# A metaformer layer on one core: the middle units of the convolution and the first sweep of the scan, written out in place of loops on the engines

## The chip, the core and the metric

The kernel runs on one core of one Trainium2 chip. What counts is the time of one execution on the device, in microseconds, as the median of several runs. Engines are named as in the profile: PE is TensorE, DVE is VectorE, ACT is ScalarE, POOL is GpSimd, SP is SyncE, which issues all transfers here. PEld is PE's loading of weights.

## What is computed

Of the reference, cut to what matters (`x` is 16 x 128 x 64 x 64, float32; `g_pos`, `g_neg` are three sets of 3 x 3 kernels for 128 channels):

```python
def conv(x):
    v = dac(x)                            # clip, round to 8 bits
    fv = patches(v) + 0.1 * patches(v) ** 3
    outs = [einsum('bctfyx,ocyx->btfo', fv, g_pos[i] - g_neg[i]) for i in range(3)]
    mem_out = adc(outs[-1])               # scale, round, clip
    for i, bit in enumerate(reversed(range(3))):
        mem_out = mem_out + adc(outs[i]) * 2.0 ** bit
    return mem_out * output_factor + bias

def ffn(x):                               # tokens: 16 x 4096 x 128
    Wx = x @ W.T
    Wx = (Wx - mean(Wx)) * rsqrt(var(Wx) + 1e-5) * gamma + beta
    step: yt = sigmoid(wx_t + yt @ V.T)   # a scan over the 4096 tokens
    return all yt

x = x + conv(layernorm over channels(x))
t = tokens(x);  t = t + ffn(layernorm(t))
```

## The kernel before

The work has two stages. The first is the convolution with all that goes before the scan, in 32 units of half an image (`UNITS`). A unit takes two slabs of x through normalisation and rounding (`std_x`, `normalise`, `dac`), a cubic and a transform along one direction (POOL's `transform`, split into a high and a low float16 part), 162 matmuls of 128 x 128 weights with 512 columns (`component`, L2618, in the groups `m0` to `m5`), rounding and summing of three sets (`round_y0`, `difference_12`, `sum_1`), the residual, the product with W and its statistics (`transpose_t`, `times_w`, `transpose_w`, `stats_t`, `bn_tile`). The order of all this is written out by hand for each engine. Units 0 to 3 and 24 to 31 have an order of their own; in between all units have the same order, `step(U)`, which reaches to neighbours with `U.at(n)`. For POOL, ACT, DVE and PE the helper `loop` (L267) makes of it a loop on the engine: `Fori(0, LOOPS)` with 5 passes, the body four units long, so units 4 to 23. A count that a semaphore is waited for then lies in a register (`Unit.count`). SP's part of those units (L411) is written out already.

The second stage, class `Scan`, is the recurrence. The 4096 tokens of 16 images are split into 32 chunks that run side by side (K = 32), so 128 steps are left, after 12 steps of warm-up. A step runs four groups of images in turn: PE multiplies the last y with V (L3510), DVE adds scale x wx (L3442), ACT takes the sigmoid (L3409); the next step's PE waits for ACT. Eight steps are a window, four windows a round (`RING`), four rounds a sweep (`ROUNDS`). For each window SP loads wx and t (2048 KB each, `load_wx`, L3295, and `load_t`, L3299), POOL adds y to t in place, in two halves (L3387), and SP stores the sum to `out` (`store`, L3312). There are four slots for t: `load_t` for the next round must wait until the store of the same slot has landed (L3331, L3333), and SP issues in order, so what stands behind that wait waits as well. ACT may not begin a window before POOL has added the one two before it (L3418). The last two wx windows of the last round (`kept`) serve the warm-up too and stay on the chip, and the first round's wx and the first window of t are loaded while the convolution ends.

In the scan, too, the rounds are loops on the engines: ACT has all four rounds in one (`rounds`, L3264), DVE three and the fourth written out (`wx_rounds`, L3459), POOL three and the fourth (L3391), PE the first written out and three in a loop (L3522), SP two in a loop (L3337) and the rest written out. SP's loads and stores in the loop take their addresses from registers. After the sweep DVE looks whether the chunks' starts have settled; if not (`if_again`, L3268), further sweeps follow, as a loop over v. With the inputs here the first sweep is enough.

```python
        def loop(eng, step):
            with eng.Fori(0, LOOPS) as i:
                for n in range(LOOP0, LOOP0 + 4):
                    step(Unit(n, i))
```

Of the kernel before, what the change touches and what calls it, by code (L numbers as in the profile page):

```python
# [18 lines left out]
RING = 4  # L19
# [60 lines left out]
def phase1(nc, x, x_tok, g_pos, g_neg, bias, input_factor, output_factor, w_ffn_t, v_t, gamma, beta,  # L80
# [21 lines left out]
    with ctx:  # L102
# [162 lines left out]
        LOOP0, LOOPS = 4, 5  # L265

        def loop(eng, step):  # L267
            with eng.Fori(0, LOOPS) as i:
                for n in range(LOOP0, LOOP0 + 4):
                    step(Unit(n, i))  # L270

        def x_tok_of(u, h):

# [2922 lines left out]
class Scan:  # L3196


    def __init__(self, nc, stack, out, windows, affine, banks, ident, wx_buf):
# [6 lines left out]
        ROUNDS = STEPS // (WIN * RING)  # L3206
# [41 lines left out]
        def steps_before(v, r, u):  # L3248
            return (v * ROUNDS + r) * (RING * WIN) + WARM_STEPS + u * WIN
# [12 lines left out]
            return bank[:, 0:GI * K].rearrange("p (b k) -> p b k", k=K)  # L3262

        def rounds(eng, v, do_round):  # L3264
            with eng.Fori(0, ROUNDS) as r:
                do_round(v, r)

        def if_again(eng, sweep, after=None):  # L3268

# [18 lines left out]
        def sync(sp):  # L3288
            def window(view, s, u):
                if isinstance(s, int):  # L3290
                    return view[s, u].rearrange("c b n -> c (b n)")
                return view[bass.ds(s, 1), u].rearrange("a c b n -> (a c) (b n)")

            def load_wx(s, u):
                sp.dma_start(wx_w[u][:, :, :, :].rearrange("c b j k -> c (b j k)"), window(windows.dram["wx"], s, u))\  # L3295
                    .then_inc(wx_in[u], 16)

            def load_t(s, u):
                sp.dma_start(t_w[u].rearrange("c b j k -> c (b j k)"), window(windows.dram["t"], s, u))\  # L3299
                    .then_inc(t_in[u], 16)  # L3300

            def z_used(v, r, u):

                for g in range(GROUPS):
                    sp.wait_ge(z_ready[g], steps_before(v, r, u) + WIN)

            def store(v, r, u):

                sp.wait_ge(added, windows_before(v, r, u) + 1 + ADDED_CREDIT)
                w = r * RING + u  # L3310
                dst = out[w] if isinstance(r, int) else out[bass.ds(w, 1)].rearrange("a c n -> (a c) n")
                sp.dma_start(dst, t_w[u].rearrange("c b j k -> c (b j k)")).then_inc(stored[u], 16)  # L3312

            def store_last(v):

                for half in range(2):
                    sp.wait_ge(added_late, v * GROUPS + 2 * half + 2)
                    imgs = slice(half * IMAGES // 2, (half + 1) * IMAGES // 2)
                    sp.dma_start(out[ROUNDS * RING - 1].rearrange("c (b n) -> c b n", b=IMAGES)[:, imgs],
                                 t_w[RING - 1].rearrange("c b j k -> c b (j k)")[:, imgs])\  # L3320
                        .then_inc(stored_last if half else stored[RING - 1], 16)

            def round_and_loads(v, r, wx_slots):

                for u in range(RING):
                    if u < wx_slots:
                        z_used(v, r, u)
                        load_wx(r + 1, u)
                    store(v, r, u)
                    if u:  # L3330
                        sp.wait_ge(stored[u - 1], (v * ROUNDS + r + 1) * 16)  # L3331
                        load_t(r + 1, u - 1)
                sp.wait_ge(stored[RING - 1], (v * ROUNDS + r + 1) * 16)  # L3333
                load_t(r + 1, RING - 1)

            def sweep(v):
                with sp.Fori(0, ROUNDS - 2) as r:  # L3337
                    round_and_loads(v, r, RING)
                round_and_loads(v, ROUNDS - 2, KEPT_FROM)
                for u in range(RING - 1):  # L3340
                    store(v, ROUNDS - 1, u)
                store_last(v)

            for u in range(RING):
                if not wx_extra[u]:
                    load_wx(0, u)
                if not t_extra[u]:
                    load_t(0, u)
            sweep(0)

            def all_stored(sweeps):
                for u in range(RING):
                    sp.wait_ge(stored[u], sweeps * ROUNDS * 16)
                sp.wait_ge(stored_last, sweeps * 16)

            all_stored(1)

            def again_sweep(v):

                for u in range(RING):  # L3360
                    sp.wait_ge(stored[u], v * (ROUNDS * 16))
                for u in range(RING):
                    load_wx(0, u)
                    if u == RING - 1:
                        sp.wait_ge(stored_last, v * 16)
                    load_t(0, u)
                sweep(v)

            def again_sweeps():
                all_stored(K)  # L3370

            if_again(sp, again_sweep, again_sweeps)

        def gpsimd(pool):
            pool.sem_inc(added, ADDED_CREDIT)

            def do_round(v, r):
                for u in range(RING):
                    pool.wait_ge(t_in[u], (v * ROUNDS + r + 1) * 16 + t_extra[u])

                    last_window = isinstance(r, int) and r == ROUNDS - 1 and u == RING - 1
                    for first, end in ((0, WIN // 2), (WIN // 2, WIN - 2 if last_window else WIN)):
                        for g in range(GROUPS):
                            pool.wait_ge(y_ready[g], steps_before(v, r, u) + end)
                        steps = slice(first, end)
                        tt, yy = t_w[u][:, :, steps, :], y_w[:, u % 2, :, steps, :]
                        last = nc.gpsimd.tensor_tensor(tt, tt, yy, ALU.add)  # L3387
                    last.then_inc(added, 1)

            def sweep(v):  # L3390
                with pool.Fori(0, ROUNDS - 1) as r:  # L3391
                    do_round(v, r)
                do_round(v, ROUNDS - 1)


            for g in range(GROUPS):
                pool.wait_ge(y_ready[g], WARM_STEPS)
            nc.gpsimd.tensor_copy(ends[:, :, :], last_y).then_inc(ends_copied, 1)
            sweep(0)
            if_again(pool, sweep)  # L3400
# [30 lines left out]
        def vector(dve):  # L3431
# [24 lines left out]
                window(wx_w[u], steps_before(v, r, u))  # L3456

            def wx_rounds(v):
                with dve.Fori(0, ROUNDS - 1) as r:  # L3459
                    for u in range(RING):  # L3460
                        do_window(v, r, u)
                for u in range(KEPT_FROM):
                    do_window(v, ROUNDS - 1, u)
                for n in range(WARM):
# [25 lines left out]
        def tensor(pe):  # L3490
# [24 lines left out]

            def do_round(v, r):
                for u in range(RING):
                    window(u % 2, steps_before(v, r, u), 0, isinstance(r, int) and u == 0)

            def sweep(v):  # L3520
                do_round(v, 0)
                with pe.Fori(1, ROUNDS) as r:  # L3522
                    do_round(v, r)

            sweep(0)

# [53 lines left out]
```

## Time and profile before

| | us |
|---|---|
| median of 3 runs | 1756.69 (1756.57 to 1757.05) |
| the profiled execution | 1755.01 |
| span of its instructions | 1753.2 |
| PE busy in the span | 1612.4 (92%) |
| DVE busy | 1416.5 (81%) |
| POOL busy | 1320.5 (75%) |
| ACT busy | 1256.1 (72%) |

All durations below come from the profiled execution; the median stands 1.68 us over it. Busy times count neither waits nor register operations nor jumps. The matmul loop of the convolution takes the span up to about 1500 us, the scan runs from about 1513 to 1743 us. In the views of the trace, a piece "issue" in the chain of waits is time in which an engine waited for nothing that the profile shows, and the brackets of the timeline give how long the engine was idle before the row, and what ended it.

### The profile page before, as it was taken

The numbers are of one execution on the slowest core, as the hardware profiler recorded it, in microseconds if no ns is written. First come the engines' busy times: TensorE is split into PE (matmuls) and PEld (weight loads), VectorE is DVE, ScalarE is ACT, GpSimd is POOL, SyncE is SP. The second block draws the span as 40 slices with busy tenths as digits, with TensorE's granted clock in tenths as the row PEclk, the third lists the DMA queues.
The fourth block names the chain that finished last, engine by engine and source line by source line (L and its number), as shares of the span: only waits on it lengthen the run. The fifth ranks groups of instructions, "written<-read, shape, count | busy, mean of one in ns | idle before, by whom it ended". The sixth has DMA issues, their size and how long they took to land.

```text
span 1753.2 us, 31772 instructions
## 1 busy us (share of the span) xinstructions
PE 1612.4 (92%) x8880; PEld 952.9 (54%) x8880; DVE 1416.5 (81%) x4029; ACT 1256.1 (72%) x2826; POOL 1320.5 (75%) x914
## 2 busy tenths in 40 slices
PE   1389999999999999999999999999999999798895
PEld 0134555555555555555555555554555555687774
DVE  8789987888788878887888788888787666797785
ACT  5476887777777777777777777777776555697785
POOL 5659988888888888888888888877788612076656
PEclk9999999999999999999999999999999999898997
DMA  4012343232323222222223222232222136879998
GB/s 156 1 62 83 97 131 99 97 97 88 103 95 102 87 98 97 98 96 97 97 97 98 97 97 97 97 108 85 97 73 85 61 105 244 341 288 407 414 391 333
DMA packets 95566, 240.78 MB, mean 137 GB/s; under 512 B 5776, under 2 KB 72464, under 8 KB 88848
## 3 DMA queue, kind: packets, MB, share of 16 engines
q1 hardware_dynamic: 95376, 238.57, 37.8%
q8 instruction: 79, 1.29, 0.3%
q14 instruction: 111, 0.91, 0.2%
HBM read 137.63 MB, written 100.66 MB: 136 GB/s over the span
## 4 chain that ended last, share of the span: by engine, by line
PE 83%; issue 6%; DVE 5%; ACT 3%; POOL 2%; DMA 0%; DVEq 0%; ACTq 0%; SPq 0%; POOLq 0%
PE bank L2618 60%; PE bank L3510 9%; PE bank L2599 6%; PE bank L2587 3%; PE bank L2606 3%; PE bank L2568 1%; ACT arena L764 1%; DVE st_x L1569 1%; POOL arena L3387 1%; DVE arena L1679 0%; DVE nm_x L1588 0%; ACT side L3409 0%; POOL arena L504 0%; DVE st_t L1704 0%; POOL arena L575 0%
## 5 line engine op out<-in xcount | busy, mean ns | idle before, releaser
L2618 PE MATMUL bank<-arena,side 128*128 128x512 f16 x2592 | 601.5, 385 | 38.4 <-DVE side L1558 28.5
L2618 PE MATMUL bank<-side 128*128 128x512 f16 x2592 | 598.1, 383 | 4.3 <-ACT arena L831 3.1
L2618 PEld LDWEIGHTS bank<-arena,side 128*128 128x128 f16 x2592 | 252.4, 98 | 324.6 <-issue 37.6
L2618 PEld LDWEIGHTS bank<-side 128*128 128x128 f16 x2592 | 252.2, 98 | 284.5 <-ACT arena L831 3.6
L581 POOL TENSOR_TENSOR arena<-arena 128x1024 f32<-128x1024 f32 x62 | 148.7, 2406 | 124.8 <-ACT arena L854 124.7
L867 ACT ACTIVATE arena<-bank,rs_t 128x128 f32<-128x128 f32 x512 | 146.0, 373 | 108.6 <-issue 51.3
L3510 PE MATMUL bank<-side,vt 128*128 128x128 f32 x1112 | 195.8, 327 | 26.1 <-ACT side L3409 23.6
L764 ACT ACTIVATE arena<-arena,nm_x,rk_x 128x128 int16<-128x128 f32 x512 | 203.7, 492 | 10.1 <-DVE nm_x L1588 6.4
L3409 ACT ACTIVATE side<-z,shift 128x128 f32<-128x128 f32 x560 | 187.7, 395 | 31.9 <-DVE z L3442 19.3
L3510 PEld LDWEIGHTS bank<-side,vt 128*128 128x128 f32 x1112 | 171.1, 200 | 50.8 <-ACT side L3409 33.6
L3387 POOL TENSOR_TENSOR arena<-arena,side 128x2048 f32<-128x2048 f32 (+1 forms) x32 | 142.5, 4464 | 62.1 <-ACT side L3409 47.2
L537 POOL TENSOR_TENSOR arena<-arena 128x896 f32<-128x896 f32 (+1 forms) x58 | 179.8, 3099 | 4.3 <-DVE arena L1604 4.3
L575 POOL TENSOR_TENSOR side<-arena,side 128x448 f16<-128x448 f32 (+1 forms) x96 | 122.7, 1303 | 61.0 <-ACT side L805 60.9
L1704 DVE BATCH_NORM_STATS2 st_t<-bank 128x6 f32<-128x128 f32 x512 | 113.6, 284 | 65.6 <-PE bank L2587 64.8
L575 POOL TENSOR_TENSOR arena<-arena 128x448 f16<-128x448 f32 (+1 forms) x96 | 123.9, 1314 | 40.4 <-ACT arena L805 40.1
L3442 DVE SCALAR_TENSOR_TENSOR z<-arena,scale,bank 128x128 f32<-128x128 f32 x368 | 116.4, 347 | 38.0 <-issue 16.3
L2599 PEld LDWEIGHTS bank<-wct,arena 128*128 128x128 f32 x1024 | 134.3, 194 | 21.1 <-issue 3.0
L2599 PE MATMUL bank<-wct,arena 128*128 128x128 f32 x1024 | 136.6, 277 | 2.4 <-ACT arena L867 2.4
L876 ACT ACTIVATE arena<-bank 128x512 f32<-128x512 f32 x128 | 77.1, 602 | 62.2 <-PE bank L2606 59.6
L1679 DVE TENSOR_SCALAR arena<-arena 128x2048 int16<-128x2048 int16 x96 | 104.8, 1094 | 20.0 <-ACT arena L837 10.5
L844 ACT ACTIVATE arena<-arena,cs_col 128x1024 int16<-128x1024 f32 x96 | 110.8, 1154 | 2.1 <-DVE arena L1664 2.0
L1569 DVE BATCH_NORM_STATS2 st_x<-arena 128x6 f32<-128x128 f32 x512 | 104.6, 276 | 3.2 <-DMA arena<-in_x_tok 3.2
(132 smaller groups left out, 2704.3 us busy)
## 6 DMA issues: line engine op xcount, KB each, us to landing
arena<-in_x_tok SPq DMA_DIRECT2D x64, 512.0 KB, 3.5
arena<-in_x SPq DMA_DIRECT2D x64, 512.0 KB, 4.7
t_scratch<-arena SPq DMA_DIRECT2D x64, 512.0 KB, 3.3
wx_scratch<-arena SPq DMA_DIRECT2D x64, 512.0 KB, 2.9
arena<-t_scratch SPq DMA_DIRECT2D x15, 2048.0 KB, 14.6
out<-arena SPq DMA_DIRECT2D x15, 2048.0 KB, 19.4
arena<-wx_scratch SPq DMA_DIRECT2D x6, 2048.0 KB, 15.4
side<-wx_scratch SPq DMA_DIRECT2D x4, 2048.0 KB, 20.9
```

The source lines that it names most:

```text
L537: nc.gpsimd.tensor_tensor(D[:, 0:n * 4 * K], wide[:, first + 2 * K:first + 2 * K + n * 4 * K], wide[:, first:first + n * 4 * K], ALU.subtr ...
L575: nc.gpsimd.tensor_tensor(L[u.image][there], F[here], H[u.image][there], ALU.subtract)\
L581: nc.gpsimd.tensor_tensor(t_buf[:, h, :], t_buf[:, h, :], x_buf[:, h, :], ALU.add)\
L764: last = nc.scalar.activation(q[:, tile_cols(k)], x_tok_of(u, h)[:, tile_cols(k)], ACT.Identity, bias=nm_x[:, h, k:k + 1], scale=rk_x[:, h ...
L867: last = nc.scalar.activation(wn[:, t, k, :], w_bank(u, t)[:, tile_cols(k)], ACT.Copy, scale=rs_t[:, 2 * h + t, k:k + 1])
L1569: last = nc.vector.bn_stats(st_x[:, h, k, :], x_tok_of(u, h)[:, tile_cols(k)])
L2599: last = nc.tensor.matmul(w_bank(u, t)[:, tile_cols(k)], t_cols(h, t, k), wct[:, :], start=True, stop=True)
L2618: ins = nc.tensor.matmul(by_k(bank[u.pair(k)][:, :]), weights[:, c, g, tap, :], data, start=first and n == 0, stop=n == 3 * TAPS - 1, skip ...
L3387: last = nc.gpsimd.tensor_tensor(tt, tt, yy, ALU.add)
L3409: nc.scalar.activation(y_w[:, slot, g * GI:(g + 1) * GI, jj, :], z[:, g, jj % 2, :, :], ACT.Sigmoid, bias=shift[:, 0:1]).then_inc(y_ready[ ...
L3442: nc.vector.scalar_tensor_tensor(out=z[:, g, jj % 2, :, :], in0=wx[:, g * GI:(g + 1) * GI, jj, :], scalar=scale[:, 0:1], in1=cols(zp[g][jj ...
L3510: nc.tensor.matmul(cols(zp[g][jj % 2]), vt[:, :], prev_y(slot, jj, g), start=True, stop=True)\
```

## The change

Every loop over units and rounds of the first sweep becomes a Python loop, so that each engine gets its instructions written out one after the other, with waits for constants. The further sweeps (v in a register) keep their loops. The number and order of the working instructions are the same.

```diff
--- before.py
+++ after.py
@@ -265,9 +265,8 @@
         LOOP0, LOOPS = 4, 5
 
         def loop(eng, step):
-            with eng.Fori(0, LOOPS) as i:
-                for n in range(LOOP0, LOOP0 + 4):
-                    step(Unit(n, i))
+            for n in range(LOOP0, LOOP0 + 4 * LOOPS):
+                step(Unit(n))
 
         def x_tok_of(u, h):
 
@@ -3262,8 +3261,13 @@
             return bank[:, 0:GI * K].rearrange("p (b k) -> p b k", k=K)
 
         def rounds(eng, v, do_round):
-            with eng.Fori(0, ROUNDS) as r:
-                do_round(v, r)
+
+            if isinstance(v, int):
+                for r in range(ROUNDS):
+                    do_round(v, r)
+            else:
+                with eng.Fori(0, ROUNDS) as r:
+                    do_round(v, r)
 
         def if_again(eng, sweep, after=None):
 
@@ -3334,8 +3338,12 @@
                 load_t(r + 1, RING - 1)
 
             def sweep(v):
-                with sp.Fori(0, ROUNDS - 2) as r:
-                    round_and_loads(v, r, RING)
+                if isinstance(v, int):
+                    for r in range(ROUNDS - 2):
+                        round_and_loads(v, r, RING)
+                else:
+                    with sp.Fori(0, ROUNDS - 2) as r:
+                        round_and_loads(v, r, RING)
                 round_and_loads(v, ROUNDS - 2, KEPT_FROM)
                 for u in range(RING - 1):
                     store(v, ROUNDS - 1, u)
@@ -3388,8 +3396,12 @@
                     last.then_inc(added, 1)
 
             def sweep(v):
-                with pool.Fori(0, ROUNDS - 1) as r:
-                    do_round(v, r)
+                if isinstance(v, int):
+                    for r in range(ROUNDS - 1):
+                        do_round(v, r)
+                else:
+                    with pool.Fori(0, ROUNDS - 1) as r:
+                        do_round(v, r)
                 do_round(v, ROUNDS - 1)
 
 
@@ -3456,9 +3468,14 @@
                 window(wx_w[u], steps_before(v, r, u))
 
             def wx_rounds(v):
-                with dve.Fori(0, ROUNDS - 1) as r:
-                    for u in range(RING):
-                        do_window(v, r, u)
+                if isinstance(v, int):
+                    for r in range(ROUNDS - 1):
+                        for u in range(RING):
+                            do_window(v, r, u)
+                else:
+                    with dve.Fori(0, ROUNDS - 1) as r:
+                        for u in range(RING):
+                            do_window(v, r, u)
                 for u in range(KEPT_FROM):
                     do_window(v, ROUNDS - 1, u)
                 for n in range(WARM):
@@ -3515,12 +3532,16 @@
 
             def do_round(v, r):
                 for u in range(RING):
-                    window(u % 2, steps_before(v, r, u), 0, isinstance(r, int) and u == 0)
+                    window(u % 2, steps_before(v, r, u), 0, isinstance(r, int) and r == 0 and u == 0)
 
             def sweep(v):
                 do_round(v, 0)
-                with pe.Fori(1, ROUNDS) as r:
-                    do_round(v, r)
+                if isinstance(v, int):
+                    for r in range(1, ROUNDS):
+                        do_round(v, r)
+                else:
+                    with pe.Fori(1, ROUNDS) as r:
+                        do_round(v, r)
 
             sweep(0)
 
```

What it does to the order of instructions is shown at two places on DVE; the code after the change stands one line higher up to L3260 and some lines lower from there on. The first place is the turn of the unit loop. Before, the body of four units ends so (L1724 is `bn_tile`, the statistics of Wx; L268 the loop):

```order
L1718 RECIPROCAL rs_t<-sd_t 128x4
L1713 BN_AGGR mv_t<-st_t 128x2 x4
L1629 REGISTER_ALU
L1631 SCALAR_TENSOR_TENSOR bank<-arena,bank 128x512
L1724 ISA
L1724 BN_STATS bn_sums<-arena 128x6
L268 REGISTER_ALU
L268 COMPARE_AND_BRANCH
```

and begins so, with `difference_12` (L1637):

```order
L268 UNCONDITIONAL_BRANCH
L268 ISA
L1637 TENSOR_TENSOR bank<-arena,bank 128x512
L259 REGISTER_ALU
L1654 SCALAR_TENSOR_TENSOR arena<-bank,arena 128x16x32
L259 REGISTER_ALU
L1645 SCALAR_TENSOR_TENSOR arena<-arena,bank 128x512
L1672 SCALAR_TENSOR_TENSOR bank<-arena,bank 128x512
```

Now the same place, at the end of each unit, reads:

```order
L1717 RECIPROCAL rs_t<-sd_t 128x4
L1712 BN_AGGR mv_t<-st_t 128x2 x4
L1630 SCALAR_TENSOR_TENSOR bank<-arena,bank 128x512
L1723 BN_STATS bn_sums<-arena 128x6
L1636 TENSOR_TENSOR bank<-arena,bank 128x512
L1653 SCALAR_TENSOR_TENSOR arena<-bank,arena 128x16x32
L1644 SCALAR_TENSOR_TENSOR arena<-arena,bank 128x512
L1671 SCALAR_TENSOR_TENSOR bank<-arena,bank 128x512
```

The jump and the register operations between the working instructions are gone, and the order of the rest is the same. The second place is the beginning of the scan's first round on DVE. Before (L3442 is the step's addition, L3459 the loop over rounds; `arena` and `side` are where the wx windows lie):

```order
L3442 SCALAR_TENSOR_TENSOR z<-arena,scale,bank 128x128 x48
L3459 UNCONDITIONAL_BRANCH
L3459 ISA
L3438 ISA
L3441 REGISTER_ALU
L3442 SCALAR_TENSOR_TENSOR z<-arena,scale,bank 128x128 x4
L3438 REGISTER_ALU
L3441 REGISTER_ALU
L3442 SCALAR_TENSOR_TENSOR z<-arena,scale,bank 128x128 x4
```

Now:

```order
L2537 TENSOR_TENSOR shift<-beta_col,shift 128x1
L3454 SCALAR_TENSOR_TENSOR z<-arena,scale,bank 128x128 x112
L3454 SCALAR_TENSOR_TENSOR z<-side,scale,bank 128x128 x64
L3454 SCALAR_TENSOR_TENSOR z<-arena,scale,bank 128x128 x64
L3454 SCALAR_TENSOR_TENSOR z<-side,scale,bank 128x128 x64
L3454 SCALAR_TENSOR_TENSOR z<-arena,scale,bank 128x128 x64
L3454 SCALAR_TENSOR_TENSOR z<-side,scale,bank 128x128 x64
L3454 SCALAR_TENSOR_TENSOR z<-arena,scale,bank 128x128 x128
L3489 TENSOR_TENSOR arena<-arena,side 128x4x64 x4
```

The 560 additions of warm-up and sweep stand in one piece, without a jump and without a register operation for each step.

## Rows read from the trace of the kernel before

**Rows 1.** The page, its first lines: span, busy us, share, instructions.

```profile
span 1753.2 us, 31772 instructions
...
PE 1612.4 (92%) x8880; PEld 952.9 (54%) x8880; DVE 1416.5 (81%) x4029; ACT 1256.1 (72%) x2826; POOL 1320.5 (75%) x914
```

**Rows 2.** Chain of waits, unit loop: start us, us, what.

```profile
254.22 5.95 PE bank L2618 x27
...
421.11 2.99 issue
...
430.35 5.95 PE bank L2618 x27
...
473.99 5.95 PE bank L2618 x27
...
561.25 5.95 PE bank L2618 x27
...
606.47 5.95 PE bank L2618 x27
...
958.72 5.95 PE bank L2618 x27
```

**Rows 3.** Busy time by engine, second pass: stretch, length, busy us, PE clock, DMA, GB/s.

```profile
421.00:597.00 176.00, 174.77 (x969) 97.01 (x967) 144.94 (x425) 130.07 (x281) 152.06 (x113) 1.00 0.29 97
```

**Rows 4.** Timeline at the first turn: start us, us, engine, instruction, [idle before].

```profile
422.41 1.14 ACT L867 ACTIVATE arena<-bank,rs_t 128x128 f32<-128x128 f32 x4 [1.29 <-issue]
...
424.30 0.70 DVE L1637 TENSOR_TENSOR bank<-arena,bank 128x512 f32<-128x512 f32 x1 [3.19 <-issue]
...
429.72 0.63 PE L2606 MATMUL bank<-ident,arena 128*128 128x128 f32 x4 [0.93 <-DVE st_t L1704]
```

**Rows 5.** Chain of waits, scan, first three rounds.

```profile
1535.30 39.90 PE bank L3510 x234
...
1577.78 6.32 issue
...
1587.29 1.79 issue
...
1631.20 5.74 issue
...
1640.12 2.06 issue
```

**Rows 6.** Busy time by engine, scan (last three columns: PE clock, DMA share, GB/s).

```profile
1600.00:1640.00 40.00, 34.12 (x199) 29.66 (x198) 31.50 (x100) 33.19 (x100) 30.97 (x7) 0.94 1.00 408
...
1660.00:1670.00 10.00, 10.00 (x61) 8.78 (x61) 9.15 (x30) 9.46 (x30) 5.91 (x2) 1.00 0.62 235
...
1715.00:1735.00 20.00, 19.63 (x113) 17.09 (x112) 18.58 (x58) 19.63 (x58) 19.32 (x5) 0.95 0.94 367
```

**Rows 7.** Waits of SP's queue, 1545 to 1745 us: us in total, times, longest.

```profile
SPq L3299 <- DMA out<-arena: 111.1, 10, 19.2
```

**Rows 8.** Timeline of the scan, from 1636 us: store, loads, POOL, ACT, DVE.

```profile
1636.66 0.36 SPq L3312 DMA_DIRECT2D out<-arena  x1
...
1651.67 15.74 SPq L3299 DMA_DIRECT2D arena<-t_scratch  x2
...
1703.59 8.97 POOL L3387 TENSOR_TENSOR arena<-arena,side 128x2048 f32<-128x2048 f32 x2 [13.33 <-DMA arena<-t_scratch]
...
1712.67 1.28 ACT L3409 ACTIVATE side<-z,shift 128x128 f32<-128x128 f32 x4 [6.72 <-POOL arena L3387]
...
1713.96 21.06 DVE L3442 SCALAR_TENSOR_TENSOR z<-arena,scale,bank 128x128 f32<-128x128 f32 x60 [7.08 <-PE bank L3510]
```

**Rows 9.** DMA queues, code packets (q8 PE's): 1545 to 1620, 1630 to 1647, 1647 to 1745 us.

```profile
q8 instruction: 4, 0.07, 0.3%
...
q14 instruction: 4, 0.03, 0.5%
...
q14 instruction: 4, 0.03, 0.1%
```

## The prediction

> **What bounds the kernel now.** I first read the busy lines of the page: TensorE (PE) is busy 92% of the span [rows 1]. An average says nothing of where a loop turns round, so the second view is the chain of waits, for the loop over units 4 to 23. Its recurring piece of 27 matmuls is a ruler. From 430.35 to 473.99 us is one unit, 43.64 us, and from 430.35 to 561.25 are three, 43.63 us each [rows 2]. From 561.25 to 606.47, across the turn of the loop, it is 45.22 us [rows 2]. So each turn costs 1.59 us, and the starts of the piece a pass apart say the same: 176.13 and 176.12 us for the first two passes, and 704.50 us from the first of five (254.22) to the last (958.72) [rows 2]. In a whole pass of 176 us PE is busy 174.77 us [rows 3]: away from the turn there is nothing to gain on PE, and what the other engines do is hidden behind it.
>
> The third view is the timeline at a turn. At 421.11 us VectorE (DVE) has a piece "issue" of 2.99 us in the chain [rows 2]; the timeline shows that DVE stood 3.19 us before `difference_12` (L1637), ScalarE (ACT) 1.29 us before `w_normalise` (L867), both for no wait that the profile knows, and that PE then stood 0.93 us for DVE's statistics of t (L1704) [rows 4]. That is the price of a jump back: the engine has to fetch the code there. PE pays it at second hand.
>
> The fourth view is the chain of waits in the scan. Two turns stand in it, each in two pieces: 6.32 and 1.79 us at 1577.78 and 1587.29 us, 5.74 and 2.06 us at 1631.20 and 1640.12 us, 15.91 us together [rows 5]. At the third turn (about 1684 us, on ACT and PE alone) no such piece stands. Whoever stopped here would take the 15.91 us as won.
>
> The fifth view is the busy table with its DMA share. While the scan computes, the DMA engines are full: 1.00 from 1600 to 1640 us and 0.94 from 1715 to 1735 us, and only from 1660 to 1670 us 0.62 [rows 6]. SyncE (SP) waits 111.1 us for stores of `out` to land before it may reuse their slots for t [rows 7]. In the timeline the same is seen from the other end: GpSimd (POOL) stands 13.33 us for a window of t, and ACT then 6.72 us for POOL [rows 8]. So in the scan's second half the engines, although they lost 15.91 us at the turns, still arrive before their data. **The convolution is bound by PE, the scan by its transfers.**
>
> **The change, part by part.**
>
> *Turns of the unit loop.* Four are removed (five passes). Each costs 1.59 us by the ruler; over all four, 704.50 us for 16 units [rows 2] against 16 x 43.635 = 698.16 us. Gain: 6.3 us, all on PE's path. Nothing takes it back later: units two to four of a pass repeat to 0.01 us, so the units after the loop begin from the same state, only earlier.
>
> *Entry and exit of the unit loop.* A jump goes at the entry on each engine. Within 5 us of either the chain has no piece "issue" like that at a turn; I take 0, and the bound is one turn, 0 to 1.6 us.
>
> *Register operations.* Each engine loses the ones that set the counts of its waits. On PE they are hidden: it is busy 174.77 of 176 us [rows 3]. In the scan DVE is no faster where its code is written out already: its last 60 instructions, 15 steps of four groups, take 21.06 us, 1.40 us a step [rows 8], and in its loop a step, eight matmul records, takes 39.90/234 x 8 = 1.36 us [rows 5]. 0.
>
> *SP's loop in the scan, with addresses in registers.* One turn goes. SP waits for stores 111.1 us in ten waits [rows 7]; what it saves before such a wait is waited there. 0.
>
> *Turns of the scan.* Here the two ends are far apart. If the engines set the pace, 15.91 us go. If the transfers do, only idle time of the DMA engines can be won: (1 - 0.62) x 10 = 3.8 us and (1 - 0.94) x 20 = 1.2 us, together 5.0 us [rows 6]. Why they idle is in the timeline: the store issued at 1636.66 us lets go of its slot only at 1667.4 us (the second of the two loads that begin at 1651.67 us), and SP, which stands behind it, has by then nothing else in the queue [rows 8]. A transfer of 2 MB is over when the slowest of 16 DMA engines is, and code is fetched over DMA too. In the 17 us round the second turn four packets of 8 KB were fetched, as many as in the 98 us after it [rows 9]. A turn thus burdens some DMA engine with extra packets just when they are full, and the store before 1667 us was the latest of all. Straight code needs one fetch a page, well spaced; at this rate (four in 98 us) half the packets vanish. I take half of the 5.0 us: 2.5 us; the ends are 0 (something else makes that engine late) and 5.0 us.
>
> One thing is added. PE's queue of code packets shows four in the 75 us from 1545 us and none at all in the 115 us from 1630 us (no such row in the windows that cover them) [rows 9], while PE ran the scan's loop to its end: the body of that loop stayed with PE. Written out, PE fetches on: at four in 75 us, about 7 packets of 16 KB more. They are why I do not take the whole 5.0 us. In the Trainium skill, Runtime: NRT & Kernel Launch, section on instruction fetch mechanics, instruction memory is a FIFO that is refilled in order and no cache; by that PE would have fetched its body again in each round, writing it out would add no packets, and the whole 5.0 us could be taken: 11.3 us in all, 1745.4 us. The trace disagrees (none in 115 us), and I go by it.
>
> **Sum.** 6.3 + 2.5 = 8.8 us. The profiled execution took 1755.01 us (span 1753.2 us [rows 1] and 1.8 us around it): 1746.2 us. The median of the three runs lies 1.68 us above that execution, so for a median: **1747.9 us**.
>
> **The rivals.**
>
> *The scan gives nothing.* PE's added packets make another DMA engine the late one, and the idle time stays. 1756.7 - 6.3 = 1750.4 us. For it: the DMA share of 1.00 before the gap [rows 6]. Against: the burst of packets at the turn is gone.
>
> *The engines set the pace in the scan.* Then all 15.91 us go: 1756.7 - 6.3 - 15.9 = 1734.5 us. For it: the chain names these pieces and no DMA from 1577 to 1684 us. Against: the share of 1.00, and POOL's 13.33 us for t after both turns were already lost [rows 8]; without the turns that wait only grows.
>
> *The added code packets cost what the turns gave.* A store is not over before its slowest engine, and 16 KB at a sixteenth of 408 GB/s [rows 6] take an engine 0.64 us: seven packets on one engine 4.5 us, 1756.7 - 6.3 + 4.5 = 1754.9 us, no difference that can be told. For it: the empty stretch of PE's queue [rows 9]. Against: the packets that go.
>
> *Slower: PE waits for its pages under full DMA queues.* Place: the scan from its second round. Price: what a fetch cost when it came too late there, 5.74 to 6.32 us [rows 5], 7 times, some 42 us on the path from step to step. Of it the 15.9 us of the turns and the 6.3 us of the convolution come off: about 20 us slower, 1776.5 us. It decides from the point at which a page lasts shorter than its fetch. A page of 16 KB lasts about 75/4 = 19 us here. Against: four such packets fell in 1545 to 1620 us, and the piece of 39.90 us from 1535.30 us has no stall in it [rows 5, 9].
>
> **How the numbers follow.** Forecast (6.3 us and 1 to 5 us from the scan) 0.60; the scan gives nothing 0.22; engines set the pace 0.07; gain given back 0.06; slower 0.05. A measurement of this kernel tells 0.2%, 3.5 us, from no change. Faster by more: 0.60 + 0.22 + 0.07 = 0.89; within: 0.06; slower: 0.05. The range takes in the first two with the bounds of their terms: at the high end nothing from the scan and 1.1 us of the 6.3 lost among the units after the loop, 1751.5 us; at the low end 5.0 us from the scan and 1.6 us for entry and exit, 1743.8 us, and 0.8 us for the scatter between executions: 1743.0 us. It leaves out 0.18.
>
> **What would show it.** The ruler of 27 matmuls should run through at 43.63 us, units 4 to 23, with no piece "issue" of 3 us in DVE's row. In the scan the pieces of 6 and 2 us should be gone, and waits of POOL for t and of ACT for POOL should be longer and begin earlier; the DMA share should be 1.00 throughout, with the 0.62 filled up. PE's queue should show code packets up to the end. I am wrong in the scan if ACT and POOL don't wait for t although the turns are gone, or if the last store lands over 5 us earlier against the scan's first load; wrong in the convolution if a unit takes other than 43.63 us.

## The result and the profile after

The change takes 1742.75 us as the median of four runs (1741.58 to 1744.44), the kernel before beside it 1756.63 (1754.68 to 1757.05): ratio 0.9921 (95% interval 0.9909 to 0.9933). So 13.9 us went, where 8.8 were forecast, and 1742.75 lies just under the range. The profiled executions, 1755.01 and 1741.58 us, differ by 13.4 us, and their traces tell where it went.

The page's first lines after, to be read beside [rows 1]:

```profile
span 1739.7 us, 30401 instructions
...
PE 1609.6 (93%) x8880; PEld 952.6 (55%) x8880; DVE 1426.5 (82%) x4029; ACT 1253.1 (72%) x2826; POOL 1318.2 (76%) x914
```

The working instructions are the same in number; the 1371 that are missing are the loops' jumps, register operations and the like.

The chain of waits after, units 4 to 23, the ruler of [rows 2] (start us, us, what):

```profile
253.52 5.95 PE bank L2617 x27
...
428.06 5.95 PE bank L2617 x27
...
558.97 5.95 PE bank L2617 x27
...
602.60 5.95 PE bank L2617 x27
...
951.68 5.95 PE bank L2617 x27
```

From 558.97 to 602.60 us, where the turn stood, is 43.63 us now, as long as a unit inside a pass. Sixteen units take 951.68 - 253.52 = 698.16 us where they took 704.50 [rows 2]: 6.34 us. No piece "issue" of 3 us is left. That unit 4 begins 0.70 us earlier than before is scatter: e1 below, with the same unit code as the change, begins it at 255.34 us, 1.8 us later, and e2, which leaves the unit loop as it was, at 255.46 us, 1.2 us later than the kernel before.

The scan, from its first load to the end of the span, took 1753.2 - 1545.47 = 207.7 us before and takes 1739.7 - 1538.16 = 201.5 us after: **6.2 us, where the forecast had 2.5 and an upper end of 5.0.** "First load" means the first that `load_wx` issues in the rounds; the windows that are loaded ahead of it (until 1519 us in the kernel before) do not count. It is in these rows of the timeline, before and after; the other end is the span above:

```profile
1545.47 0.35 SPq L3295 DMA_DIRECT2D arena<-wx_scratch  x1
...
1538.16 0.33 SPq L3299 DMA_DIRECT2D arena<-wx_scratch  x1
```

The busy table after, at the same distances from that load as [rows 6] (columns: stretch, length, busy us of PE, PEld, DVE, ACT, POOL, PE clock, DMA share, GB/s), then the tail from 1727.7 us to the end, and the whole scan:

```profile
1592.70:1632.70 40.00, 39.59 (x234) 34.23 (x233) 35.53 (x118) 37.30 (x117) 25.98 (x7) 1.00 1.00 416
1652.70:1662.70 10.00, 8.20 (x45) 7.53 (x45) 6.56 (x20) 8.14 (x24) 4.38 (x2) 0.83 0.99 403
1707.70:1727.70 20.00, 14.13 (x84) 12.10 (x82) 14.42 (x47) 14.28 (x44) 18.19 (x5) 0.97 0.99 395
...
1727.70:1739.70 12.00, 0.58 (x2) 0.09 (x2) 2.06 (x6) 0.00 (x0) 0.00 (x0) 0.50 0.54 223
...
1538.00:1740.00 202.00, 167.23 (x960) 145.19 (x959) 152.77 (x489) 158.43 (x482) 137.88 (x31) 0.92 0.97 396
```

The 0.62 [rows 6] has become 0.99, and 0.94 has become 0.99. The same table before, for the tail of the scan, which the prediction did not read, and for the whole of it:

```profile
1735.00:1753.20 18.20, 0.58 (x2) 0.09 (x2) 3.15 (x9) 0.44 (x2) 4.65 (x2) 0.57 0.64 265
...
1545.00:1753.00 208.00, 168.08 (x962) 146.13 (x961) 154.72 (x489) 160.76 (x482) 137.98 (x31) 0.90 0.94 384
```

Over the whole scan the DMA engines idled 0.06 x 208 = 12.5 us before and idle 0.03 x 202 = 6.1 us after; the difference, 6.4 us, is the gain within the rounding. So it is the idle time of the transfers that went, as the forecast had it, but more of it. By stretch: the two of [rows 6] idled 3.8 and 1.2 us and now idle 0.1 and 0.2 us, 4.7 us less; the tail idled 0.36 x 18.2 = 6.6 us and still idles 0.46 x 12.0 = 5.5 us, 1.1 us less.

The waits in the scan after (us in total, times, longest), beside [rows 7] and [rows 8]:

```profile
SPq L3303 <- DMA out<-arena: 115.4, 10, 18.4
...
POOL arena L3395 <- DMA arena<-t_scratch: 27.0, 5, 12.9
...
ACT side L3421 <- POOL arena L3395: 10.8, 3, 5.4
...
DVE z L3454 <- DMA arena<-wx_scratch: 5.7, 1, 5.7
```

POOL now waits for t five times instead of twice (14.9 us before), ACT for POOL three times instead of once, and DVE for wx: all engines arrive earlier and wait for the transfers. The code packets after, PE's (q8) and the others' (q14), 1639.7 to 1737.7 us, for [rows 9]:

```profile
q8 instruction: 6, 0.10, 0.4%
q14 instruction: 7, 0.06, 0.2%
```

PE fetches to the end now, as forecast. But the q14 packets in this stretch are seven, against four in the stretch of [rows 9] that answers to it. Three of the seven belong to the scan's end, from 195 us behind the first load on; before, the packets there come 201 us behind it and more, past 1745 us. Four against four: straight code did not halve the packets there, and still the gap is gone.

### The profile page after: what moved, and what is told of

Same layout as the page of the kernel before. It is cut to its first block, busy times and chain, and to the rows that moved or that the text cites. A ratio compares the mean times of both kernels' runs of the same rounds, so it can differ in the third digit from the quotient of the medians.

```text
span 1739.7 us, 30401 instructions
## 1 busy us (share of the span) xinstructions
PE 1609.6 (93%) x8880; PEld 952.6 (55%) x8880; DVE 1426.5 (82%) x4029; ACT 1253.1 (72%) x2826; POOL 1318.2 (76%) x914
## 4 chain that ended last, share of the span: by engine, by line
PE 85%; issue 5%; DVE 4%; ACT 3%; POOL 2%; DMA 1%; DVEq 0%; ACTq 0%; SPq 0%; POOLq 0%
PE bank L2617 63%; PE bank L3527 8%; PE bank L2598 6%; PE bank L2605 3%; PE bank L2586 3%; PE bank L2567 1%; POOL arena L3395 1%; DMA arena<-wx_scratch 1%; ACT arena L763 1%; ACT side L3421 1%; DVE st_x L1568 0%; DVE nm_x L1587 0%; POOL arena L503 0%; DVE arena L1678 0%; POOL arena L574 0%
```

## The experiments

All runs are compared with the kernel before on the same chip, 1757.32, 1757.52 and 1757.61 us in the three sets. "Scan" is the time from its first load to the end of the span in the profiled execution; "q14" counts the code packets of all engines but PE from 9.5 us ahead of that load to the end of the profile. Where a kernel gets instructions that do no work, they write a small buffer, `idle`, that is new in it; the cuts of the edits below leave that out.

| run | median us | ratio (95%) | scan us | q14 |
|---|---|---|---|---|
| before | 1756.63 | 1 | 207.7 | 24 |
| the change | 1742.75 | 0.9921 (0.9909 to 0.9933) | 201.5 | 19 |
| e1 unit loop only | 1740.36 | 0.9901 (0.9887 to 0.9915) | 199.2 | 12 |
| e2 scan only | 1750.47 | 0.9958 (0.9946 to 0.9970) | 201.9 | 20 |
| e3 unit loop and DVE's scan | 1743.30 | 0.9919 (0.9906 to 0.9932) | 201.5 | 16 |
| e4 change, DVE held | 1742.24 | 0.9917 (0.9905 to 0.9929) | 201.4 | 19 |
| e5 before, +60 | 1744.42 | 0.9921 (0.9907 to 0.9935) | 199.9 | 13 |
| e6 unit loop only, +95 | 1750.66 | 0.9960 (0.9946 to 0.9973) | 208.4 | 23 |
| e7 change, more DVE code | 1745.82 | 0.9935 (0.9921 to 0.9948) | 207.6 | 23 |
| e8 change, DVE's loop kept | 1740.44 | 0.9908 (0.9893 to 0.9923) | 198.7 | 15 |
| e9 before, +128 | 1756.71 | 0.9996 (0.9987 to 1.0005) | 209.1 | 24 |
| e10 before, +100 | 1744.58 | 0.9920 (0.9906 to 0.9933) | 199.0 | 14 |
| e11 unit loop only, +128 | 1740.87 | 0.9908 (0.9893 to 0.9923) | 200.1 | 12 |

### The two halves apart: e1, e2, e3

e1 takes the first hunk of the change alone and leaves every loop of the scan; e2 takes all others; e3 is e1 with DVE's loop of the scan written out too.

```diff
-            with eng.Fori(0, LOOPS) as i:
-                for n in range(LOOP0, LOOP0 + 4):
-                    step(Unit(n, i))
+            for n in range(LOOP0, LOOP0 + 4 * LOOPS):
+                step(Unit(n))
```

> Only the unit loop is written out; all loops of the scan are kept. Theory (the convolution gained 6.3 us at four turns, the scan about 6 us by itself, the two add): 1749.5 to 1750.8 us, and the scan as long as before, about 208 us from its first wx load to the end of the span. Rival (what the convolution gained is larger, because the units after the loop, 24 to 31, also gained, and the scan little): 1746 us or less.

> Only the scan's first sweep is written out; the unit loop is kept. Theory: the scan's part alone, about 6.2 us less than before, 1750.0 to 1751.0 us, with 201 to 202 us from the scan's first wx load to the end of the span. Rival (the scan gains only the 2.5 us of the forecast, the rest of the gain lay elsewhere): 1754 us.

> Unit loop written out, and of the scan DVE's loop alone; ACT, PE, POOL and SP keep theirs there. Theory (the DMA engine that carries DVE's code is the late one; its packets at the turns are what cost): as fast as the whole change, 1742 to 1744 us. Rival 1 (the turns of all engines count, DVE's about a fourth): 1748 us. Rival 2 (the code packets that the written-out PE adds cost as forecast, 0.64 us each): faster than the change by 2 to 4 us, 1739 to 1741 us.

e2 and e3 came out in their ranges. **e1 did not: its median is below that of the whole change, with no line of the scan touched.** Its scan takes 199.2 us, 8.5 less than before, with the same loops in it. Its time lies in the rival's range, but not for the rival's reason, since the gain is in the scan. And with e1, e3's number no longer speaks for e3's theory: the unit loop alone had already taken the turns' packets out of the scan, so that writing out DVE's loop on top had none left to remove. The waits of DVE in the scan of e1 have no "issue" in them, where the kernel before has 16.6 us in six (us in total, times, longest):

```profile
DVE z L3441 <- PE bank L3509: 13.1, 11, 5.6
DVE z L3441 <- DMA arena<-wx_scratch: 5.7, 1, 5.7
DVE arena L3471 <- POOL arena L3386: 4.0, 1, 4.0
DVE worst_all L3481 <- PE bank L3527: 0.7, 1, 0.7
```

And the DMA queues of e1 from 1575 to 1689 us (packets, MB, share of 16 engines). In e1 DVE begins its second round at 1574.18 us and its third at 1618.11, so the stretch holds both, but for the first 0.8 us, and the turn between them:

```profile
q1 hardware_dynamic: 3288, 47.92, 100.4%
q8 instruction: 2, 0.03, 0.1%
```

There is no q14 row: in 114 us neither DVE, ACT, POOL nor SP fetched any code. In the kernel before, where both turns lie between 1575 and 1689 us, the same view has this row:

```profile
q14 instruction: 13, 0.11, 0.2%
```

So in e1 DVE turns its loop on code that it still holds, and the "cost of a loop" in the scan of before is no cost of a loop. What differs is where DVE's code lies: the code of the units ahead of it is longer.

### Was the standing of DVE the cost? e4

The whole change, with DVE kept busy for some 8 us at the start of the second and third round, where it stood at the turns before.

```diff
+                        if r:
+                            for n in range(40):
+                                nc.vector.tensor_reduce(idle[:, 40 * (r - 1) + n:40 * (r - 1) + n + 1], ident[:, :], AX.X, ALU.max)
```

> The whole change, and DVE held up for about 8 us at the start of the second and of the third round, by 40 reductions each whose results are not used: the time of the two turns is back, their code packets are not. Theory (the transfers set the pace, the 15.9 us of DVE at the turns were covered): within 1 us of the change, 1742 to 1744 us. Rival (the engines' time at the turns set the pace, if only in part): 5 to 16 us more than the change, 1748 us and up.

The timeline of e4 shows the two holds:

```profile
1571.49 7.81 DVE L3476 TENSOR_REDUCE idle<-ident 128x1 f32<-128x128 f32 x40
...
1623.95 7.82 DVE L3476 TENSOR_REDUCE idle<-ident 128x1 f32<-128x128 f32 x40
```

1742.24 us, scan 201.4 us: 15.6 us of DVE's time cost nothing. In its place POOL's wait for t shrank from 27.0 to 10.0 us. So the 15.91 us of [rows 5] were covered, as the prediction had it, and the scan of before lost its time through the transfers.

### Where DVE's loop lies: e5, e6, e9, e10, e11

The theory that e1 led to: code is fetched in blocks of 128 instructions (8 KB a packet on q14); DVE's scan loop has a body of 291 instructions; where it lies over three blocks it stays, where it lies over four it is fetched again at each turn. To test it, one-column memsets were put at the very start of DVE's program, where DVE waits for the first tokens of x anyway. They do nothing but move the code behind them: by 60, 128 and 100 places in the kernel before (e5, e9, e10), by 95 and 128 places in e1 (e6, e11).

```diff
             nc.vector.memset(ones_row[0:1, :], 1.0).then_inc(s["ones_set"], 1)
+            for n in range(60):
+                nc.vector.memset(scan.idle[:, n:n + 1], 0.0)
```

> The kernel before with 60 one-column memsets put into VectorE's program at its very start, where VectorE waits for the first x_tok anyway; every loop is kept. Nothing changes but that the later instructions of VectorE lie 60 places further on. Theory (where the 291 instructions of VectorE's scan loop lie against the blocks of 128 instructions, 8 KB, in which code is fetched: over four blocks before, over three when the unit loop is written out): the body now lies over three blocks, its code packets in the scan's rounds go, the two waits of 6 and 2 us at the turns and the late DMA engine with them, and the scan takes 199 to 200 us from its first load in place of 207.7: 1748 to 1750.5 us, ratio 0.995 to 0.996 (1 us may be lost at the start). Rival (a loop on the engines costs the scan its 6 to 8 us in itself, wherever its body lies): 1756.5 to 1758.5 us, the scan 207 to 208 us.

> The kernel with the unit loop written out and all scan loops kept (1740.4 us on its first run), with 95 one-column memsets at the start of VectorE's program. Theory (place of VectorE's loop body): the body lies over four blocks again, so the stalls at the turns, the code packets and a DMA engine some 7 us late come back: the scan 205 to 208 us from its first load in place of 199.1, 1746.5 to 1750 us. Rival (writing out the unit loop freed the scan in another way, for example by what else is fetched): 1740 to 1742 us, the scan 199 to 200 us.

> The kernel before with 128 one-column memsets at the start of VectorE's program in place of 60: everything behind them moves by exactly one block of 128 instructions, so each loop body lies against the blocks as in the kernel before. Theory (place against the blocks): the 8 us of the scan and the 4 us of the unit loop that 60 memsets took away are back: the scan 207 to 208.5 us from its first load, the stretch of the 20 middle units as in the kernel before within 0.5 us, 1756.5 to 1760 us (up to 2 us may be lost at the start). Rival (any shift, or the memsets in themselves, free the loops): 1743 to 1750 us, the scan about 200 us.

> The kernel before with 100 one-column memsets. By VectorE's stalls in the scan of the kernel before (ahead of the first and the eighth z of a round, and 0.17 us ahead of the 121st) the body of 291 instructions starts about 112 places into a block; 100 places on it starts about 84 places into one and ends at 375 of 384, so that it still lies over three blocks. Theory: the scan 199 to 200.5 us from its first load, without a stall at its turns, 1743 to 1751 us, with the unit loop's own turns anywhere between 0 and 6.3 us cheaper. Rival (it is the place of the first instruction in its block that matters, the nearer to the end the worse, and not the number of blocks): stalls of 1 us or more at both turns and the scan 203 us or more.

> The unit loop written out, all scan loops kept, with 128 one-column memsets at the start of VectorE's program: more than the 95 that made it 10 us slower, but a whole block. Theory (place against the blocks): as with no memsets, the scan 199 to 200 us from its first load, 1740 to 1743 us. Rival (the memsets or the code that they add slow the kernel): 1749 us or more, the scan 205 us or more.

All five went the theory's way, three of them a little beyond its ranges: e6 by 0.7 us and its scan by 0.4, the scan of e9 by 0.6 and that of e11 by 0.1. e5 lies 3.6 us under its range, for a reason given below. **60 memsets bring the kernel before to 0.9921, as much as the whole change; 128 of them bring nothing (0.9996).** In e1, 95 cost 9.8 us against 128 (1750.66 and 1740.87), which cost nothing. The chain of waits in the scan of e6 has the turns back (start us, us, what), the pieces of [rows 5]:

```profile
1573.02 6.43 issue
...
1582.62 1.78 issue
...
1626.20 5.95 issue
...
1635.32 2.02 issue
```

The stalls lie ahead of the first and of the eighth z of the body, and so they do in before and e9; in the kernel before 0.17 us more stand ahead of the 121st. Between the eighth and the 121st lie 113 of the body's 128 z, 256 of its 291 instructions in the trace: two blocks of 128. So the body begins about 112 places into a block. In e1 it begins 2209 places later in DVE's program than in the kernel before (counted in the traces), 33 more than 17 blocks, so about 17 places into a block; 95 more make 18 whole blocks, the place of before. e5 puts it at about 44 and e10 at about 84. Four blocks were thus tried at one place alone, in three kernels, and three blocks at three places; where between 84 and 112 the limit lies, no run shows. The busy table shows the DMA share (last but one column) in the 10 us of the gap, some 114.5 us after the first load, one row for each of five kernels:

e6 (unit loop only, +95):

```profile
1655.20:1665.20 10.00, 10.00 (x61) 8.71 (x60) 9.47 (x30) 9.89 (x30) 6.87 (x2) 1.00 0.63 233
```

e9 (before, +128):

```profile
1660.30:1670.30 10.00, 10.00 (x60) 8.63 (x59) 9.49 (x30) 9.85 (x31) 7.30 (x2) 1.00 0.63 250
```

e5 (before, +60):

```profile
1658.90:1668.90 10.00, 8.97 (x47) 8.36 (x47) 7.13 (x22) 8.81 (x25) 4.39 (x2) 0.70 1.02 431
```

e1 (unit loop only):

```profile
1655.90:1665.90 10.00, 8.77 (x48) 8.17 (x48) 7.21 (x23) 8.70 (x25) 4.41 (x2) 0.83 1.01 421
```

e4 (change, DVE held):

```profile
1653.00:1663.00 10.00, 9.90 (x60) 8.47 (x58) 8.90 (x30) 9.34 (x31) 8.08 (x3) 1.00 0.95 388
```

The gap of 0.62 [rows 6] is there in e6 and e9 (0.63), and filled in e5, e1 and e4. It follows the place of the code, not the loops, and not DVE's standing.

How it comes about can be read from when the 16 parts of a transfer land. For the last store of the second round the last part lands 7.4 us after the middle one in the kernel before, 7.5 in e6 and 7.6 in e9; 2.5 us in e1, 2.6 in e5, 2.2 in e10, 3.0 in the change and 3.3 in e4. The middle one is the ninth of the 16 that the traces record for that store. The load of the next round's t stands behind that store in SP's queue [rows 7, 8], so the late part empties the queue.

e5 missed its number (1744.42 against 1748 to 1750.5) because the shift did something in the unit loop that I had left out. The ruler of e5:

```profile
255.36 5.95 PE bank L2620 x27
...
955.70 5.95 PE bank L2620 x27
```

700.34 us for 16 units, 4.16 less than before [rows 2], with the loop still there; 704.33 in e9. At a turn DVE stands some 2.0 us instead of 3.2. The waits of DVE there in e5, where the kernel before has 12.7 us in four, 3.3 the longest:

```profile
DVE bank L1639 <- issue: 8.1, 4, 2.2
```

So even the turn of a loop far too long to stay costs PE 1.59 us or 0.55 us (2.18 / 4), by its place. That body was fetched again in either case: q14 has 50 packets from 254 to 958 us in before, e5, e9 and e10 alike. Why the wait is shorter I have not settled.

### What a packet of DVE's code costs: e7, e8

e7 is the whole change with 64 one-column memsets ahead of each DVE window of the second and third round, four blocks of code more. e8 is the whole change with DVE's loop of the scan kept, in a place where it stays.

```diff
+                            for n in range(64 if r else 0):
+                                nc.vector.memset(idle[:, 64 * (u % 2) + n:64 * (u % 2) + n + 1], 0.0)
```

> The whole change with 64 one-column memsets ahead of each window of VectorE in rounds 2 and 3, 512 instructions or four blocks of code more in the scan, some 4 us of work a window where VectorE has over 10 us of slack. Theory (each added code packet stands in one DMA engine's queue and makes that engine's part of a window late by about 0.8 us, and the last engine ends the window): 1743.5 to 1746.5 us, the scan 202.5 to 205 us from its first load in place of 201.5. Rival (packets of code fetched ahead of need cost nothing): 1741.5 to 1743.5 us, the scan 201 to 202 us.

> The whole change, except that VectorE's loop over the scan's first rounds is kept (its body lies over three blocks, as with the unit loop alone written out); TensorE, ScalarE, GpSimd and SyncE are written out. Theory (the price of writing the scan out is in VectorE's added packets, since writing out VectorE's loop alone took the scan from 199.1 to 201.4 us and the other four engines' nothing more): 1740 to 1741.5 us, the scan 199 to 200 us. Rival (TensorE's seven packets of 16 KB cost as much by themselves): 1742 to 1744 us, the scan 201 to 202 us.

e8: scan 198.7 us, 0.3 under its range, and 1740.44 us, 2.3 us below the change, although PE, ACT, POOL and SP are written out and q8 has 12 packets in it, as many as in the change, against 7 in e1. So PE's added packets cost nothing that shows, and the 2.3 us by which written-out scans (201.4 to 201.9 us in the change, e2, e3 and e4) lag the well-placed loops (198.7 to 200.1 us in e1, e5, e8, e10 and e11) are DVE's: e3 has four q14 packets more than e1 and a scan 2.3 us longer.

e7: 3.1 us more than the change by the medians, in the range expected, and 2.5 us by the ratios; but the intervals of the two overlap (0.9921 to 0.9948 and 0.9909 to 0.9933). The 0.8 us a packet of its theory came from no row; four packets more in 2.5 us make 0.6 us each. Its runs scatter more than the others' (1744.88 to 1750.72), and the profiled one is the longest of them, with a scan of 207.6 us, beyond the 205 expected, so its view is of the worst case and not of the median. In it the gap is back without any turn on DVE (the memsets take 11.0 us in eight windows, and e4 shows that 15.6 us at the starts of the rounds are covered):

```profile
1655.80:1665.80 10.00, 8.73 (x53) 7.59 (x53) 9.20 (x90) 8.45 (x26) 5.03 (x2) 1.00 0.72 273
```

The last part of the store of above lands 5.8 us after the middle one there. That speaks for the packets themselves as the cause.

All the runs together say it more firmly. Count q14 in each from 29.5 to 143.5 us behind its first load (1575 to 1689 us in the kernel before). The five kernels with a scan of 198.7 to 200.1 us (e1, e5, e8, e10, e11) have 1 to 3 packets in that time, the four with 201.4 to 201.9 us (the change, e2, e3, e4) have 6 to 9, and the four with 207.6 us and more (before, e6, e7, e9) have 12 or 13, whether a turn brings them or straight code. PE's packets, 3 or 6 in the same time, do not sort the scans: e8 has 6 and the shortest scan. The pairs that the theory holds for equal, e1 with e11 and e5 with e10, agree within 0.6 us by their medians.

## Why the prediction was right and wrong

*Turns of the unit loop, 6.3 us.* Right: 6.34 us, in every kernel that writes the loop out, and each unit at 43.63 us. What I took for the price of a jump back is a price of this jump in this place, though: a shift of DVE's code gave 4.16 of the 6.34 us with the loop kept (e5).

*Entry and exit, register operations, SP's loop: 0.* Right. From unit 20's ruler to the first load of the scan, which takes in the exit, it is 586.75 us before and 586.48 after, and e8, which writes out PE, ACT, POOL and SP in the scan, is no faster than e1, which does not (1740.44 and 1740.36 us).

*Turns of the scan, 2.5 us with ends 0 and 5.0.* This is the step that failed: the term was mis-sized, and measured 6.2 us, outside its own ends. "only idle time of the DMA engines can be won" holds, and the size was wrong in two ways. Half of the 5.0 us of the two stretches of [rows 6] was taken, where 4.7 us of them went. And the sum ended at 1735 us: the tail behind it gave another 1.1 us, which lifts the term over its upper end (4.7 and 1.1 us leave 0.4 of the 6.2 us to the rounding of the shares). The whole scan idled 12.5 us; a bound made from that would have held the 6.2 us, and the 8.5 us of e1 too, though 6.1 us of it idle after the change as well, 5.5 of them in the tail. By the prediction's own sign, too, the scan was wrong: the last store lands 206.0 us behind the first load before and 199.8 us after, more than 5 us earlier.

Of the 5.2 us between 1747.9 and 1742.75 us this term is 3.7 us. The rest is scatter: the earlier start of unit 4 (0.7), the stretch up to the first load (0.3) and the distance of the median from the profiled execution (1.2 us for the change, where 1.68 was added, 0.5).

The reason for taking half also failed. "Straight code needs one fetch a page ... half the packets vanish" is not what happened: in the scan, q14 went from 24 to 19 packets and q8 from 7 to 12. What vanished is the burst of DVE's packets at the two turns, which made one part of a store 7.4 us late, and written-out code brought back some of it (2.3 us). The mechanism, a part of a transfer made late by code packets, was the right one as far as the runs show it: packets, late part and length of the scan come and go together. Which engine's packets do it was wrong: I held back half for PE's (7 packets forecast; q8 shows 5 more in the scan), and those cost nothing that shows (e8); DVE's do.

*The engines' 15.91 us are covered.* Right (e4). The rival by which they go in full, the one by which the scan gives nothing, the one of packets that give the whole gain back and that of PE waiting for its pages are refuted by the profile after.

*What the prediction could not have seen* in one trace is that the loop of the scan was in an unlucky place. It did see that PE's loop body stayed on PE [rows 9]; the question why DVE's did not, with a body of 291 instructions, stood open in the same rows, and I did not ask it. The Trainium skill, Advanced Engine Details and Errata, section ISA Cache, gives 32 KB of it to an engine (128 KB to TensorE) in two lines of 16 KB. The traces show other lines, 8 KB a packet on q14 (0.20 MB in 24), and by e5, e6, e9 and e10 three such blocks of a loop stay and four do not. With four blocks of 8 KB, one of them taken by the next block fetched ahead, that would be 32 KB; this is my reading, and no run shows the fetching ahead. By the Trainium skill, Runtime: NRT & Kernel Launch, section on instruction fetch mechanics, a taken branch stalls if its target is not in the window held. The traces agree, 6.43 us in e6 against no stall in e1, with a window of three blocks where that page of the Trainium skill has two. The prediction had taken the FIFO of that section to mean a new fetch of the body in each round; by the rule on branches a turn whose target is held needs none.

Still open: why DVE's packets make a part of a transfer late while PE's, ACT's and POOL's do not (the traces do not say which DMA engine carries which packet), and by how much each does: 2.3 us of scan for four in e3 against e1, 2.5 to 3.1 us for four in e7, 9.8 us for eleven in e6 against e11 (23 and 12 packets).

The fastest versions are those without DVE's written-out scan: e1, e8 and e11, 1740.4 to 1740.9 us, against 1742.2 to 1743.3 us for the change, e3 and e4. Their intervals and the change's overlap; the scans (198.7 to 200.1 against 201.4 to 201.5 us, one execution of each) tell them apart.

## What to carry to other kernels

Before a loop on an engine is written out, see whether its turn fetches code: if the code queue is silent across a turn, as in e1, the turn costs nothing here, and writing the loop out can only add packets. If it is not and the body is short, move the code by some dozens of places first; here 60 idle instructions gave as much as writing everything out. A bound from idle transfers is made from the whole stage, head and tail included, and when a change makes a program longer or shorter, a gain in an untouched loop behind it may be that of its place.

## What the runs showed of the hardware

- A loop of 291 instructions on DVE cost nothing at its turns (e1, e5, e10), or 8 us each in stalls (before, e6, e9), by where it began within 128 instructions; a shift by exactly 128 changed nothing (0.9996).
- The longer stall at a turn cost DVE 5.74 to 7.09 us in the scan, with the DMA engines full (before, e6, e9), and 2.0 to 3.3 us in the convolution, where their share is 0.29 [rows 3].
- Eleven packets of 8 KB more came with 9.8 us (e6 against e11), though all packets of that queue take 0.2% of the DMA engines' time; the last of the 16 parts of a 2 MB store then landed 7.5 us after the middle one, in e1 2.5 us.
